# A two-layer mixed kernel on one core: the order of its steps replaced, and its products with a zero matrix left out

**Trace summary.** One profiled execution on the slowest core, in us unless ns is written; L12 is line 12 of the kernel. 1 busy time (PEld: TensorE's weight loads), 2 busy tenths in 40 slices (PEclk: granted clock), 3 DMA queues, 4 the chain that ended last, 5 costly groups with the idle time before them and its releaser, 6 DMA issues.

```text
span 1662.4 us, 34293 instructions
## 1 busy us (share of the span) xinstructions
PE 1471.3 (89%) x11998; PEld 1057.1 (64%) x11998; DVE 1354.6 (81%) x2194; ACT 944.3 (57%) x1667; POOL 911.3 (55%) x545
## 2 busy tenths in 40 slices
PE   6888999999999979998999689899679967977898
PEld 3554878775786667765677647777446735755565
DVE  6898887889997879849995987599699487658946
ACT  2313555466657746576556666685655763576551
POOL 1105041872732873638776768630488667764586
PEclk9999999999999989999999799999889998988999
DMA  8903455858975869878787878998588779887963
GB/s 278 261 17 104 130 174 176 217 168 284 273 239 148 263 193 283 247 204 278 233 234 174 232 267 225 298 313 289 174 261 243 166 223 278 222 221 239 286 126 70
DMA packets 293924, 361.92 MB, mean 218 GB/s; under 512 B 33752, under 2 KB 234360, under 8 KB 293496
## 3 DMA queue, kind: packets, MB, share of 16 engines
q1 hardware_dynamic: 251512, 328.12, 63.6%
q0 software_dynamic: 42240, 31.61, 10.5%
HBM read 306.09 MB, written 55.50 MB: 218 GB/s over the span
## 4 chain that ended last, share of the span: by engine, by line
PE 50%; DVE 17%; issue 11%; ACT 9%; POOL 6%; DMA 5%; SPq 1%; DVEq 0%; POOLq 0%; ACTq 0%
PE bank L1024 7%; PE bank L1102 6%; PE bank L982 4%; PE bank L934 4%; PE bank L972 4%; POOL rows L891 4%; DVE arena_c L1565 3%; PE bank L937 3%; PE bank L939 3%; PE bank L938 3%; DMA arena_c<-bc_rows 2%; DVE arena_a L1492 2%; DVE arena_c L1551 2%; PE bank L965 2%; PE bank L1161 2%
## 5 line engine op out<-in xcount | busy, mean ns | idle before, releaser
L910 POOL DMA_INDIRECT x<-outs,slot_idx x240 | 470.6, 1961 | 181.9 <-issue 98.1
L891 POOL DMA_INDIRECT rows<-xrow,slot_idx x240 | 354.4, 1477 | 233.1 <-ACT xrow L1270 85.6
L1024 PE MATMUL bank<-arena_c,ident 128*128 128x512 f32 x512 | 263.9, 642 | 49.7 <-DVE arena_c L1551 49.6
L1565 DVE TENSOR_TENSOR_SCAN arena_c<-arena_c 128x1024 f32<-128x1024 f32 x128 | 294.8, 2304 | 1.1 <-ACT arena_c L1323 0.2
L937 PE MATMUL bank<-xT_ring,mix 128*128 128x128 f16 (+1 forms) x1296 | 236.7, 222 | 16.1 <-ACT xT_ring L1347 9.3
L934 PEld LDWEIGHTS bank<-identh,zeroh 128*128 128x128 f16 x2806 | 183.9, 101 | 84.6 <-issue 55.0
L939 PE MATMUL bank<-xT_ring,mix 128*128 128x128 f16 (+1 forms) x1296 | 236.1, 221 | 0.0
L938 PE MATMUL bank<-xT_ring,mix 128*128 128x128 f16 (+1 forms) x1296 | 236.1, 221 | 0.0
L934 PE MATMUL bank<-identh,zeroh 128*128 128x128 f16 x2806 | 215.5, 224 | 14.0 <-DVE arena_a L1503 5.5
L1102 PE MATMUL bank<-mix 128*128 128x128 f32 (+1 forms) x1296 | 182.6, 285 | 20.0 <-ACT yrow L1368 15.9
L1102 PEld LDWEIGHTS bank<-mix 128*128 128x128 f32 (+1 forms) x1296 | 163.9, 196 | 41.8 <-ACT yrow L1368 19.6
(11 more groups left out here) (228 smaller groups left out, 2510.6 us busy)
## 6 DMA issues: line engine op xcount, KB each, us to landing
arena_c<-bc_rows SPq DMA_DIRECT2D x256, 512.0 KB
mix<-weights_B SPq DMA_DIRECT2D x168, 352.0 KB, 3.9
mix<-weights_B SPq DMA_DIRECT2D x168, 192.0 KB
xg<-rows SPq DMA_DIRECT2D x156, 129.0 KB, 4.2
outs<-yrow SPq DMA_DIRECT2D x156, 128.0 KB
mix<-weights_D SPq DMA_DIRECT2D x144, 128.0 KB, 3.3
mix<-weights_D SPq DMA_DIRECT2D x144, 64.0 KB
rows<-mix SPq DMA_DIRECT2D x3, 2580.0 KB, 13.2
```

The source lines that it names most:

```text
L891: pool.indirect_dma_start(out=xs_d[q % ROW_SETS], out_offset=bass.IndirectOffsetOnAxis(ap=slot_idx[:, q % RJ, c, j:j + 1], axis=0), in_=xr ...
L910: pool.indirect_dma_start(out=x[:, b, j, :], out_offset=None, in_=y_d[q], in_offset=bass.IndirectOffsetOnAxis(ap=slot_idx[:, q % RJ, c, i ...
L1024: last = pe.matmul(bank[C_BANKS[h]][:], ident[:], half(hb[:, n % RR, :], h), start=(n == 0), stop=(n == NS - 1))
L1565: dve.tensor_tensor_scan(hb[:, n % RR, :], dA[:, n % RDA, :], hb[:, n % RR, :], 0.0, ALU.mult, ALU.add).then_inc(c_scan.sem, 1)
```

**Starting point.**

| | before |
|---|---|
| median of the runs | 1666.24 us |
| the profiled execution's own time | 1664.56 us |
| its span | 1662.4 us |
| mean granted clock of TensorE | 0.957 |
| PE busy | 1471.3 us (89%), 11998 products |
| DVE busy | 1354.6 us (81%) |
| ACT busy | 944.3 us (57%) |
| POOL (GpSimd) busy | 911.3 us (55%) |
| DMA | 361.92 MB, 218 GB/s |

**Task.**

```python
# x is (8, 1024, 128) float32: 8 batches of 1024 rows
x = x + attn0(layernorm(x))   # A: q, k, v products; a gated linear recurrence over the rows; output product
x = x + moe0(layernorm(x))    # B: 8 experts, 352 hidden, top 2 of a softmax
x = x + ssm1(layernorm(x))    # C: 3-tap convolution, a selective scan with 16 states, gate, output product
x = x + moe1(layernorm(x))    # D: 8 experts, 128 hidden, top 2 with a bias, and 2 shared experts

# A: state = state * decay_t + k_t v_t ; out_t = q_t . state          (16 heads of 8x8)
# C: h = exp(dt*A) * h + dt*B_t*x_t ;   y_t = sum over n of h * C_t   (128 channels, 16 states)
# B, D: y = sum over the two chosen experts of weight * W2 (silu(W1 x) * (W3 x))
```

**Change tried.**

`ORDER` is replaced by another string with the same letters, so that every chain keeps its own order and only the interleaving of the chains differs. `WARM` becomes the empty string, which the program reads as "a" for every step: no product with the zero matrix is issued any more. The functions stay as they are.

```diff
 ORDER = (
-    "AAAAAAAAAAPAAAAWAAAAAAAWAAAAWAAokAksoWAosqkWAoskksqAoqwAskAwoWwAqqwAwsoqAsowqkkswAwoqsoqsowAsAAwAoqwwqossoAq"
-    "qAWwoAswwsowqwAqsqAWAwAAAPAWAWAAAAAAPAAAAPAAAAAkAAAoAsoqPksWkowqPsoAkwqsPoqAsPwAoPkqPAoAswsPokAkPCkPqswAwoqA"
-    "wAqwossCoCAqsowqqwossqAqowAPwwsoqwAAossqAwPwAqWWPPwAwPAAAAAAPPAAAXAAAAXAXAAAPWAXAAWAkoossoAqAAqPKAwoksPoKseq"
...
-    "TMVSRGUSTEZeLTMMSLGREeeNeUVEKZSEULVEVSNLZeEuvlGNTRuEvNUZlKeGEVSnMnTZSuSNELaluZvUMvnVnlESSLFGaFJGIFGOINJOGEGJ"
-    "GQIFJZIFOGFOGQJFQOIGOFGIJOGFFQQIFOGJOGFIOIGIFQOOFOIJGIJFJOFIGIQJOIQIQOJQJQJQQJQJQGQQ"
+    "AAAAAAAAAAAAAWAAAAAAAAAWAAAWAWAoWososqAsoAsqoAAwWqAswqAoqwAwsokAqwwAsoqswAowAAkqksokwwskoqsAoqowAksqskAwoPqA"
+    "WqwoAAskwsoqqwsqAWwwAAAWAwAPAWAAAAAAAAAAAPAPAAAAAoAsAoCqPPswokkqsoqWPAsoqPAwAwAksoAPqosksoPPPwqAwAwAsoqqwAwA"
+    "osCsoqsowwqqoPwkssoAqwsokAwCAPPAqksowqkwAAwsqqPWPAwAAwAAAAAPAPWAXPAAAAAXAAAPXAWAAAAAoAXPosAkWsowKkqsXPReAPqX"
...
+    "CSRCTeGUeMMeTELEEULNMEKEEVULRVVVZENZEvLvVuNTuUlNMEneEanvZuLlvVZNSElZTGJuMUlLanFnFNJESJFOQISFGJOeOGIIKRQJFQQO"
+    "JSQFOFGZFJISOGJeGISFOQIGJFOFOFGIJQGQOIGJFOFOSSOGFJOGGQIIIJQQGJQQJFGQJQGIGIIQIGGIGOOQ"
 )
 
 WARM = (
-    "caaamdacaacagaaaaaccaacaaabafnccfaaaaabbceabaaacaaacaadaaaaaaaebkaajaaaaaeaaaaaaaaaaaaaaaaaecbaacaaabaabaaac"
-    "acaaaaaaabaaaaaaaaaaababaacaaaaaaaaaaaaaaaaaaaaabaaaaacaaaaaaaaaaaaaaaaaaaaaaaaaaaaaeaaaaaaaaaaaaaaaaaaaaaaa"
-    "aaaaaadaabaaaaaaaaaaaaaaaaaaaaaaaaaaaancacaaaaaaaaaaaacaaaagaaaaaaaaiaaacafabgbaaaaabaaacaacaaaahaaaaaaaaaaa"
...
-    "acjadncaafnbcajbaabbaccabephjaaaakaaaakaaaaaaaaaambaaaaaaaaaaaaanchaaacobfabaaaibaehaaaaaabaaaalcaaaaaaaaaaa"
-    "aabadbaaaacaaaaaaaa"
+    ""
 )
 WARMED = ("c_sum", "a_sum", "b_turn", "b_a", "b_b", "b_c", "b_down", "sh_up", "a_value", "m_turn", "m_rank", "de_up")
 WARM_STEP = 2
```

More of the change, by code:

```diff
@@ L74 @@
 ORDER = (
-    "AAAAAAAAAAPAAAAWAAAAAAAWAAAAWAAokAksoWAosqkWAoskksqAoqwAskAwoWwAqqwAwsoqAsowqkkswAwoqsoqsowAsAAwAoqwwqossoAq"
-    "qAWwoAswwsowqwAqsqAWAwAAAPAWAWAAAAAAPAAAAPAAAAAkAAAoAsoqPksWkowqPsoAkwqsPoqAsPwAoPkqPAoAswsPokAkPCkPqswAwoqA"
-    "wAqwossCoCAqsowqqwossqAqowAPwwsoqwAAossqAwPwAqWWPPwAwPAAAAAAPPAAAXAAAAXAXAAAPWAXAAWAkoossoAqAAqPKAwoksPoKseq"
-    "AXXXwkAqXwkXokXAAseoAswPosPqkoPsAwPwqwoqARPksqPAowqswoPwAsPqRoqwRAswToqAskUoMsqTLKqwMUVRALsUUTwVMNAPRoXwqUsq"
-    "UwTLAALZMKeVwRUVwLAPUNAVSTLVUUVMTLAKAeUUAAZPKNRCMULUVPAPNZTeLAPUZAARVMAAeAPRLAVUUAKAPALAAAPVVXUNLAAoZAUXKXUT"
@@ L120 @@
-    "GQIFJZIFOGFOGQJFQOIGOFGIJOGFFQQIFOGJOGFIOIGIFQOOFOIJGIJFJOFIGIQJOIQIQOJQJQJQQJQJQGQQ"
+    "AAAAAAAAAAAAAWAAAAAAAAAWAAAWAWAoWososqAsoAsqoAAwWqAswqAoqwAwsokAqwwAsoqswAowAAkqksokwwskoqsAoqowAksqskAwoPqA"
+    "WqwoAAskwsoqqwsqAWwwAAAWAwAPAWAAAAAAAAAAAPAPAAAAAoAsAoCqPPswokkqsoqWPAsoqPAwAwAksoAPqosksoPPPwqAwAwAsoqqwAwA"
+    "osCsoqsowwqqoPwkssoAqwsokAwCAPPAqksowqkwAAwsqqPWPAwAAwAAAAAPAPWAXPAAAAAXAAAPXAWAAAAAoAXPosAkWsowKkqsXPReAPqX"
+    "ookwAswqqkRoAAPsXKokksAoqsowAPwAsqRokqwPwAwXPksqoPXPsqwXwPqAMowseAowLqsToRAUUqsTMMqoLwLAsVsoTRqUqwUKXwNVMUAP"
@@ new lines @@
+    "LwsUqTZLKVewURUANKAAVwALMUUTLKAAUMUPVATeAZPUVNLVUCRAPNAPVZULAARTLAeMUPSZXPAVVAPAVALUAKRAAPKUANUALAVAAeosLXeU"
+    "PMTVUZqoALsLVoKMNRUPksALUqZXTPUAkwoVSSwXqSTAkKUsPXoUMXAVqsosSXwkXeUAqwoAVVLPoUksqRTqLkPsXAwoUwPXLKsPZUoqAVoN"
+    "RAewKAMwsLowNVUqPwAkskPwUTqLsAosZSqqUwPeoVRwMsqqALUoNKsTMVPZAPqweLoXwLASsASqPUAUwwNRTAUAVLZAwKVPUPRAPMeAUVNS"
+    "ALPKUZPLPSGGUeUSTNPKRVPMVPAZAPSUPLRePPePANPUATLePUAZVAVAAPNAMLPAZVUPLAUAAUAAMATNAVZTLUULVMoUVVLosRKGsANGAUok"
+    "qUGTAwKqUsoMqLkZLGskqRewAMVVNosToLkVUZAUsLUARUSwoVqoVAqTsqKXkGGVUMwKAULUXeoTSswsCwkLNkkARwMUXoXeqAVLUwCCRACK"
@@ new lines @@
+    "CosUXCwqCAoXCCqKssLCXSCVZACCUwosCCoCqCAXsLUSXeXCXCKqCZLoNRXMCCTRCCCwACCbACsVqXoLqVwsAAwwSeqUNwqbdbwZdCwcxUwS"
+    "ANeXAdcXVhxUAAAAAAhXAAPLTPKAMbpXKAAUcxSAVXLAbAAAApAPUhAxAAeZNXdSpdRoSGeUcdhZPcxsydNLVAbRyRMeZKoAhsVdbpcobTMy"
+    "xUqLkSqcseKRpcNTkAUPboeUVPkSsRLLPhPPZAUyVoKpTxSSyRUhUVxwVPqNMTPchpPVoAbZLUMwPPPLKUUbxNsUbpRATVywTLhxZNdMqsLd"
+    "RVUydSekKUAwZoLUAehcLkVUUeoLcwSpqNKqTkVbUUsqVGRsoKxTMkMLyGVsVGkqMoULZqsoAxwNpSsAhULyUwcAocwLeVUKRAbVwoUdRZpS"
+    "qyeUcdLAqwsThKVKZwNopMUwGRLAULZssVqNxdMbodyqAUThURTewdNULMqKxoycUwVsqUbVZTswwSVeUNwASAeLUpVqAhwcxLyLVZUSAApP"
@@ new lines @@
+    "AMNyAAAPAhZPUGRLVyRULeGTAUPPMUKTSALPPKpLSMVxAGhAVTpPUUyMPNCPCBLPPCZAVPCUeULVCARPULKCPPNCUUVVATCCCCCZPAeCCUAA"
+    "CPLCMCSXCCCXAPXCXCCKACVPCALCCACPRMACKoTVsoCRCANZosACeUCACVqNUVUUkXXXxqAwoXsLkUNPbLqxXPLsehZdbdKPLoXeSUbPPxVA"
+    "ToZcNXXZdAusbVwhudTlUvplXAMSMpRUedvRqNcScyknxUbchUKLZcbAsoxTSVqXnXykLpPXXkVhpaybULohpdeXVAxUscxwdNywKKoyMqRU"
+    "XLwhkAwUNTbkVpeUZGqdsbkoAhLVLdSyRxxMwcsPeVTqUpZwLUsoUAULRMPNVScLsqxVKbwTKSUhohZUPNbVyMdcZAGppdRydSPLLwRsKxTU"
+    "oPVhqccyGebMSPsUUVLpqLdRVSKAPUNxZULqMLewcwoPqeVhbVURApTwoUKexyUbAsUZTVoNyMhuLcSGlblVKNhuvpZGsvxRwddSZRNUSBbT"
@@ new lines @@
+    "sUqwGceyqLcnpqhdULVwAKpMcSnaRyUyULxZVGhTepUNLwKVyxTMUVheLUSNUMRpRGVLAZKyATCUeCACwACACLAVAUCLUNKMUUVCSVCePARZ"
+    "LTACNVZUPMCTSUeCCLNGULKCUKCLPMRSLGPULUVVTVZUCUMCCMTKLVVRCCAPUVCSCPPUTCePVMPUKPACPPPCPLUKCPCGLUNCeCCPCAPCPCNC"
+    "RZLAUVTZNPXMVAGcebXAXUALUVAACLdcbAVxdKZAUANhAxAUXdPTMSZhpbAedLRLxAcpPVoLUUeXVdAbUXUTbPNhRopLsXVRKXyAxyMcUhyp"
+    "AVoxXscZPULNsXuVXXdbcSXXZleLxoNUbhXXydXuKvkZVSbdhAxNqqlsPvqoedZlpPAbuhnPolnxvuhSkRypwvTPXcbSPwykkcUKxpMhLcSb"
+    "swxeAPabUPVTPUpsPhncSxyKddKpMaUnRePdLVcoLpqPbRURqVAeyZUNwMTwsKRUTAXSMecoqhpxoSykKVGLLbTchksdeMURVKNcwbUkqTxd"
@@ new lines @@
+    "NpKBeSZLLAysySNAVoVRKxkNTwqURMysZZhASwhoqZpydUGSdMLRbTpxGMoycVeTUhwTLceSMNAZVewGxGpMqNhpLRKsUyoKwTsyCVsGGAKC"
+    "qNqZMwRoVCZLqLwCseRGUZCNVTMKCULTZewoAGUKSCMRGCqCNAwswqCCVoUSCsCLqMwVKCLTNCCCGeTwGZRPCDMCCeKKCUPPCeGCPRSCPVGK"
+    "CCUCLPGeSPCeCLKBCPePCVNVeRPNPCSPPZPKCTPGTPSCMNPNZcZRdUxPNMZcVGbdRLSPhKbLGSGbMeUSTxGMXRbUdTUVhXeRdxKLZLXXXNcT"
+    "cVRpZdMVLKpbhePpMUZTyUTxNhMyXVPZpNXUbSNyxNyLcSdLPZScVxPPSyhbeNXpbcVhpPXcZyXxhuybSbddpPxPybcxxecbbPhclPpKuXdP"
+    "vXyXXXXdXRunxudXhpyhXclpvvhnxZypnSRbclxTblRdaUdScddUhbyUMnLvKpdhxxpTVcMyLhLcUUTULNpaMZVyGhRSRxTepyhpVCGLyMCV"
@@ new lines @@
+    "RKLZCCUCeLCGVGNUKUTUCUVNMTeUeCCCCCKVCLUCVCLRSZUCCReNCUGZCUMCCLSCLKTCCVGVCCeMNZGGCGRCVCUCRGCUPUUCKLbGCTVMPNLb"
+    "LUPLCcPVVUTZeKSbxRcLUMbdKxUTeGVPKNhUUUbyMRdLcVZLSUGxphNTbeUNdZUyxVdPcMLLUdUVKphUVbPyZPxdVpxhcRLPePSRTLhbVNUB"
+    "dTVSGpMPcLUpxUeKhcShZdpbPcLRyMxKNVZhbyVdxSpUUpTcVPVGUMGdyLNUThbRVULcULexVbyySuLZpuhScePddMRNlGPZKTxypPbvxNcK"
+    "byhlpUnhZMLbPxdpvcheVUURPyUKcdUxyxpnTUbLLdGPVaUycMVNPhTpySdSUeVhpKSLUcLLVeRxVuhyZulSvKNUMpyCCCRTZvNlMeCnUCUC"
+    "LKVZVCnCTaLMCUPNeCCUSCUCVPCCXUZLXPCXCXLCCCVCCCXKCNCeCCVCCLSXCCPCCCUUxXbXNZycVhdLdyxpddPPbXXXbccexhbbPhdpSxpx"
@@ new lines @@
+    "PchbKpShbxhdpPcdcdduXXXbZupPcyeXPxXycKhXSPXKlPcpbPyKbxlXhpbcvvPxyhbRecxvRuyRpyhbpuxylRddTdxdcRMMblnLTUeehMTh"
+    "vdLcpGKUnyaMUTLpdnVVMxaGcTnyNhKpbeUdxhPKcZyRKLxybZRSVZGpSZRNVPGPUNyNMLGhpGTGVcMeGUxyTUeRSSKeNhLLVZTNpMUyCCTC"
+    "RVeRCSBUSLZKSMNNZTRKUVTLCCVRZMLCCRNMUVNZTCCGKPeCMPTCUeSPCKMCUTPCSRLZCMVLNPVCUPPZMTKCCPPCGCNPPCZLVCPPPKCCULGN"
+    "CKLGRPeCeSeGCCPZTUSCMGRVKeCNRZTMGCVCPbPZPGcLNeuXldRVudCcbxNlvXhMXULTpbeSvLZUKxRcdbbKSebnXxXVShKceTdupdnlhupN"
+    "XKXKySTVcxyUvalXMdXXXMbXdeyNvbhxhycXdZSeSSXUbxcXhXpLpNZxeVcyLxdnpyhKxbXphcpVnbXhZycyNySKpadcbSdybTxxchXTRpGh"
@@ new lines @@
+    "RcRbUUZexddMGRpcyMBLhpxhTRbKVKpLNdcMdbGRcTVyeMUZdxLMKhGRTNRpVyGZGxNZUehSLZVySTNpMxSUhVypULLZKNCGyeReMTCCZTVN"
+    "KCLRSURUTCSTMNeKMUCVCGCLPMCTSCVCCZVCLUeNCKLRKZMCNCRPGCZCPSVeSKPCNRTUCCGCMZCCCMTeLUCLCCGCTCVCKRUSTMCebbVCMLZL"
+    "UKCGNPPPecUVLVxNGueNPxVRZldNBPSbKchdRZbPduNTGvhxpRhPdTSPZMKMcxPSclRUbPeGZcUphePLKPGnpvRGTdyPbyeKbGpMdxMSPyXd"
+    "PcaUnLTehVKpdbuXVZbxlSKxTcLKLKcXNVvyXMXehhuUvpyxSbSXcNUpNbnxneylNVVZXyLScZSXSbXdyaXhphdcNxZZxpShyyyphTRpcRbd"
+    "dUxXKRMhRbdpxTdyhxRcUdcLebVpeeTbNhUMTLMVUMNyZKcLpVLZxNTMGUZKLyNRhdTcGZGyVKxUpRyheMKpVGGTCCSSLMCZURVGTNZeKSNR"
@@ L128 @@
[L128 to L132, removed]
@@ L133 @@
-    "aiegaooblaaaaaaaaacaaaadcbacaaadacafaljaaahdguaaaaadaaaaacanaafaabaabcbabdbaabjacdiaaklrjaamaajgkafaaaaaaaca"
-    "acjadncaafnbcajbaabbaccabephjaaaakaaaakaaaaaaaaaambaaaaaaaaaaaaanchaaacobfabaaaibaehaaaaaabaaaalcaaaaaaaaaaa"
-    "aabadbaaaacaaaaaaaa"
+    ""
 )
```

**Forecast.** No engine was taken to bound the kernel alone: the chain of waits ran half through TensorE and 17% through VectorE, with dependences, DMA and a lower clock setting the late pace. 1666 - 35 + 18 - 9 = 1640 us, range 1600 to 1688.

**Outcome.** Slower: a run takes 0.66% more time than it did.

The changed kernel took 1681.59 us, median of 20 runs (1668.86 to 1693.22), against 1672.10 us for the kernel before on the same chips (20 runs, 1661.21 to 1679.82). The ratio is 1.0066, with a 95% interval of 1.0046 to 1.0085: a small loss, clear of noise, of 11 us (the medians lie 9.5 us apart, as a ratio is taken over the runs and is not the quotient of the medians). The profiled execution is one of the long ones: it took 1691.41 us, with a span of 1689.2 us and a mean granted clock of 0.912 (0.957 before); over the 20 runs the clock lay between 0.911 and 0.927, 0.920 in the mean, against 0.954 in the mean of the runs of the kernel before in the experiments.

What follows compares the result with a forecast made beforehand.

Steps and rivals of the forecast that it cites:

- Removing the zero products gives 35 us of the 66: TensorE's issue: 2806 zero products, 157 us, go; the chain holds 66 us of them, 35 us estimated to come back.
- The fall of the clock gives 18 us back: TensorE idles more, mean clock 0.957 to 0.93, about 90 us more at 1.2 GHz: 18 us lost on the chain.
- The new order gives 9 us: Late stretches, where VectorE idles 20 to 29 us of each 100: interleaving the chains differently was to gain 9 us.
- Few waits of TensorE were for a free bank: TensorE's waits for a free bank are few, so four banks leave the new order little to collect; no separate size.
- The strongest way to the other side: Late stages led by TensorE: clock 0.90 or less, half speed for another 100 us, 1690 us; no chance of its own.

Runs made afterwards that it cites:

- products in measured waits: Order of before, its zero products replaced by 2068 ahead of 112 steps where TensorE idled 0.2 us or more for data: 1667.44 us, ratio 0.9995 to before.

**Why the prediction was wrong.**

The forecast was 1640 us, 26 us faster; the kernel became 11 us slower, 1681.59 us in the median (ratio 1.0066, 1.0046 to 1.0085). The main cause is that the change leaves out the zero products that stood in waits of TensorE. Leaving out all 2806 zero products in the unchanged order already made the kernel 0.68% slower (ratio 1.0068, medians 1685.49 against 1671.97 us), which is the whole loss. Keeping in that order only the 1014 that stand in waits brought it to 0.9954 of the time before, or 0.9974 with its two longest runs counted, and 2418 zero products put into waits of the new order took that one from 1.0066 to 1.0027.

- **Removing the zero products gives 35 us of the 66 that the chain of waits holds.** This step failed. The chain's 66 us were taken as a fund from which half comes back, and most of the zero products were taken to stand in front of waits, where 1792 of the 2806 stood ahead of steps that waited less than 0.1 us. Leaving out the 1792 zero products that had no wait in front of them to fill, 100 us of issue at 0.056 us each, made the kernel at most 0.46% faster (ratio 0.9954; over all 12 runs 0.9974, 4 us, at the edge of the noise): 4 to 8 us, not 35. The other 1014 were not a cost at all: without them the kernel is slower.
- **The fall of the clock gives 18 us back.** The size of the loss was right by luck, as its account was not. The clock fell by 0.034 (0.954 to 0.920 in the mean of the runs), not by 0.027, so that some 116 us more ran at 1.2 GHz and not 90; in the profiled executions it was 0.957 to 0.912, 154 us more. Leaving out the 1014 zero products in waits cost 0.9 to 1.1% (from 0.9974 or 0.9954 to 1.0068 of the time before), 16 to 19 us. But with these 1014 kept and made 8 columns wide the clock was 0.913, as low as in the changed kernel, and the time was 0.9990 of before: 13 of the 16 to 19 us came back with little of the clock (0.907 to 0.914 in the mean of the runs, 0.933 with 128 columns). The two parts, 4 to 8 us gained and 16 to 19 us lost, are taken from the same three kernels and so give the loss of 11 us by construction; their sum is no separate proof.
- **The new order gives 9 us.** This failed too. With no zero products in either, the new order took 1.0066 and the old one 1.0068 of the time before, a difference of nothing within about 0.35%. It moved waits: VectorE waited 21.6 us more for rows by DMA than in the kernel before (30.3 us against 8.7, and 7.0 in the unchanged order without zero products), and in the late stretch at 1300 us it idled 29.1 of 100 us, against 28.9.
- **Few waits of TensorE were for a free bank, so four banks leave little to collect.** Nothing measured speaks against this, and no run isolated it.
- **The strongest way to the other side: the clock at 0.90 or less, with an order no better, 1690 us.** This is close to what came: 0.912 in the profiled run and an order no better. Its price was about twice too high, 24 us for 11.

The Trainium skill, TensorE: Matmul & The Clock Gate, section "HAM oscillation — how this bites in real kernels", tells of a kernel whose TensorE drops to 1.2 GHz again in each wait for a transfer, and charges the slow time at (1 - 1.2/2.4), that is, half of it. The trace agrees on the two levels and on where the clock falls (0.80 where TensorE was busy 75 of 100 us, 0.98 where it was busy 91). In this kernel half of the slow time does not show in the total: 154 us more of it between the two profiled executions would be 77 us, and they lie 27 us apart (1664.56 and 1691.41 us), while 157 us of issue were dropped, of which at most 8 us are shown to have been in the way of anything. With the 1014 products of 8 columns in the order of before it was 146 us more, which would be 73 us, at 0.9990 of the time before.

What stays open is how zero products in waits help, if not mainly by the clock. It is not a quicker start after a wait: from the release to the first product took 44 to 47 ns at the median for nearly every kind of step, with wide, with narrow and without zero products. A shift in time between TensorE and the engines that it feeds is left, argued and not shown; nor is the clock's own share settled, since the narrow products also hold TensorE 31 us less and raised the mean clock a little, by 0.007. The kernel without zero products in the order of before ran on another chip than those with 1014, each against the kernel before on its own chip.

**What to carry to other kernels.**

Zero products that keep an engine busy are not one cost and one gain: sort them by whether the step behind them waits in a run without them. Here 1014 in waits were worth 0.9 to 1.1% and 1792 ahead of ready work cost 0.3 to 0.5%, so dropping all of them lost, and dropping the second kind alone was level with before or slightly faster. Such products belong to one order: carried to another they made it 1% slower than with none.

The time that an item holds in the chain of waits is an upper bound, not a fund: ask what ends next behind each piece. Of 66 us in the chain, 4 to 8 us could be had. Nor do the shares of the chain measure a change: TensorE's was 50% before, and 28% in the new order both with no zero products and with 2418 of them.

**What the runs showed of the hardware that was not expected.**

Products with 8 columns on the same 128x128 weights followed each other every 25 ns (27 ns at 1.2 GHz), and those with 128 columns every 56 ns at 2.4 GHz (26 in 1.45 us) and 107 ns at 1.2 GHz (18 in 1.93 us). The Trainium skill, TensorE: Matmul & The Clock Gate, section "Wait — 56ns, not 53.3ns?", gives 55.6 and 106.7 ns and a floor of about 25 ns start to start, and the traces agree with all three.

The clock of a run and its time go together within one kernel and not between kernels. Over the 20 runs of the changed kernel, 0.01 of clock went with 11.6 us (a line fitted to them; correlation -0.80). Yet with mean clocks of 0.914 (8-column products) and 0.950 (products in measured waits) two kernels of the same order both took 1669 us in the mean. A run that waits more may have the lower clock for that reason too, which no run here tests; either way the line is no price for the clock.
